# Two transfer queues instead of one for the first loads of a four-layer kernel

**Trace summary.** One profiled execution on the slowest core, in us unless ns is written; L12 is line 12 of the kernel. 1 busy time (PEld: TensorE's weight loads), 2 busy tenths in 40 slices (PEclk: granted clock), 3 DMA queues, 4 the chain that ended last, 5 costly groups with the idle time before them and its releaser, 6 DMA issues.

```text
span 957.7 us, 12315 instructions
## 1 busy us (share of the span) xinstructions
PE 953.8 (100%) x4238; PEld 790.5 (83%) x4238; DVE 674.4 (70%) x1012; ACT 536.2 (56%) x874; POOL 0.2 (0%) x4
## 2 busy tenths in 40 slices
PE   9999999999999999999999999999999999999998
PEld 8888888888888888888888888888888888888887
DVE  6887877778887667766665666766666767665655
ACT  6555555545666665546654555566545545665543
POOL 0000000000000000000000000000000000000000
PEclk9999999999999999999999999999999999999999
DMA  9622222224784431163503223534232235342211
GB/s 343 228 95 77 89 78 88 99 80 141 289 294 169 149 132 66 67 241 132 173 29 119 100 99 102 190 126 149 83 120 74 93 121 198 98 173 93 67 33 45
DMA packets 29917, 123.10 MB, mean 129 GB/s; under 512 B 4384, under 2 KB 5536, under 8 KB 29856
## 3 DMA queue, kind: packets, MB, share of 16 engines
q1 hardware_dynamic: 26544, 110.48, 32.8%
q10 hardware_dynamic: 3312, 11.85, 3.5%
HBM read 108.68 MB, written 13.63 MB: 128 GB/s over the span
## 4 chain that ended last, share of the span: by engine, by line
PE 99%; DMA 1%; SPq 0%; DVE 0%; issue 0%
PE ps_first L496 8%; PE ps_second L497 8%; PE ps_first L497 8%; PE ps_second L496 8%; PE ps_second L498 8%; PE ps_first L498 8%; PE ps_out L497 6%; PE ps_out L496 6%; PE ps_out L498 6%; PE ps_mix L496 5%; PE ps_mix L497 5%; PE ps_mix L498 5%; PE ps_mix L592 3%; PE ps_first L635 3%; PE ps_first L637 3%; PE ps_first L636 3%
## 5 line engine op out<-in xcount | busy, mean ns | idle before, releaser
L1055 ACT ACTIVATE hidden_hi<-hidden 128x512 fp32r<-128x512 f32 x160 | 101.3, 633 | 241.2 <-DVE hidden L1391 178.6
L1218 DVE TENSOR_TENSOR hidden_lo<-hidden,hidden_hi 128x512 fp32r<-128x512 f32 x224 | 154.5, 691 | 79.6 <-ACT hidden_hi L1055 72.2
L1218 DVE TENSOR_TENSOR ring_lo<-raw,ring_hi 128x768 fp32r<-128x768 f32 (+1 forms) x162 | 153.2, 946 | 13.3 <-ACT ring_hi L934 9.2
L1391 DVE SCALAR_TENSOR_TENSOR hidden<-ps_second,top_w,gated 128x512 f32<-128x512 f32 x128 | 96.0, 750 | 77.7 <-PE ps_second L498 76.7
L934 ACT ACTIVATE ring_hi<-raw 128x768 fp32r<-128x768 f32 x159 | 132.3, 832 | 0.0
L1044 ACT ACTIVATE gated<-ps_first 128x512 f32<-128x512 f32 x128 | 76.4, 597 | 57.3 <-PE ps_first L498 56.2
L496 PE MATMUL ps_first<-xs_hi,ring_hi 128*128 128x512 f32 x222 | 86.5, 389 | 0.0
L497 PE MATMUL ps_first<-xs_lo,ring_hi 128*128 128x512 f32 x222 | 86.4, 389 | 0.0
L498 PE MATMUL ps_first<-xs_hi,ring_lo 128*128 128x512 f32 x222 | 86.4, 389 | 0.0
L496 PE MATMUL ps_second<-xs_hi,ring_hi 128*128 128x512 f32 x222 | 86.4, 389 | 0.0
L497 PE MATMUL ps_second<-xs_lo,ring_hi 128*128 128x512 f32 x222 | 86.4, 389 | 0.0
(11 more groups left out here) (231 smaller groups left out, 1939.9 us busy)
## 6 DMA issues: line engine op xcount, KB each, us to landing
raw<-geglu_w_in SPq DMA_DIRECT2D x64, 768.0 KB, 4.3
sides<-sides_kept SPq DMA_DIRECT2D x30, 896.0 KB, 4.6
raw<-swiglu_w_in SPq DMA_DIRECT2D x15, 768.0 KB, 4.4
downs<-downs_kept SPq DMA_DIRECT2D x30, 256.0 KB, 4.6
sides_kept<-sides ACTq DMA_DIRECT2D x8, 896.0 KB, 3.6
out<-x SPq DMA_DIRECT2D x6, 512.0 KB, 4.8
x<-x_in SPq DMA_DIRECT2D x1, 2560.0 KB, 14.6
raw<-shared_w_in ACTq DMA_DIRECT2D x6, 384.0 KB, 5.5
```

Source lines behind the costliest of these rows:

```text
L1055: act.activation(hidden_hi[:, j % 2, :], hidden[:, j % 2, :], ACT.Copy).then_inc(hid_hi_done, 1)
L1218: return dve.tensor_tensor(out_lo, whole, hi.bitcast(F32), ALU.subtract)
L1391: last = dve.scalar_tensor_tensor(out=to, in0=second, scalar=top_w[:, b, k:k + 1], in1=gate, op0=ALU.mult, op1=ALU.mult)
```

**Old kernel.**

| what | value |
|---|---|
| time, median of 3 runs | 959.69 us (959.27 to 959.71) |
| the profiled execution's own time | 959.5 us |
| its span | 957.7 us |
| TensorE, PE in the profile | busy 953.8 us (100%) |
| VectorE, DVE | busy 674.4 us (70%) |
| ScalarE, ACT | busy 536.2 us (56%) |
| DMA, first 40 us | mean 338 GB/s; over the span 129 GB/s |
| issues by SyncE, from | mixing weights 0.72, identity 2.11, mask half 0 2.58, mixing weights 3.29, x of sample 0 4.40, mixing weights 5.59, mask half 1 6.29, first expert tile 8.20 us |
| issue by ScalarE | parameters 0.72 us |

**Reference program.**

```python
# x: (8, 512, 256), cond_8 = y: (8, 8)
# layer 0: a matrix mixed from 8, for each sample
masked_w = weight * mask[None, :, :]
w_bot = jnp.einsum('bg,got->bot', y, masked_w)
x = x + jnp.einsum('bnt,bot->bno', x, w_bot) + bias
# layer 1: one of 8 SwiGLU experts (argmax of y), hidden 512
hidden = jax.nn.silu(up) * gate
x = x + jnp.einsum('bsh,bdh->bsd', hidden, wd) + bd[:, None, :]
# layer 2: two of 8 GELU experts (top 2 of softmax(y)), weighted, and a shared one, hidden 1024
# layer 3: a base matrix and 8 low-rank pairs, weighted by y
```

**Patch.** SyncE's first loads are the six pieces of the mixing weights and nothing else. ScalarE issues the identity and mask half 0 once piece 0 has landed, and both halves of x of sample 0 and mask half 1 once piece 2 has landed; the latter stand behind its Exp for the softmax and the Silu that loads a function table. Nothing is computed in another way.

```diff
@@ block.sync
-            def load_mask(m):
-                columns = slice(m * P, (m + 1) * P)
-                sp.dma_start(mask[:, :, columns], mask_in[:, :, columns]).then_inc(mask_landed[m], 16)
-
-            for i in range(3):
+            for i in range(len(MIX_PIECES)):
                 load_mix_w(i)
-            sp.dma_start(eye[:, :], eye_in).then_inc(eye_landed, 16)
-            load_mask(0)
-            load_mix_w(3)
-            load_mix_w(4)
-            for c in range(CT):
-                sp.dma_start(x[:, 0, c, :], x_in[0, :, c, :]).then_inc(x0_landed[c], 16)
-            load_mix_w(5)
-            load_mask(1)
@@ block.scalar
+            def load_mask(m):
+                columns = slice(m * P, (m + 1) * P)
+                act.dma_start(mask[:, :, columns], mask_in[:, :, columns]).then_inc(mask_landed[m], 16)
+
             act.dma_start(params[:, :], params_in).then_inc(params_landed, 16)
+
+            act.wait_ge(mix_w_landed[0], 16)
+            act.dma_start(eye[:, :], eye_in).then_inc(eye_landed, 16)
+            load_mask(0)
 
             input_sample = act.alloc_register("input_sample")
...
             act.wait_ge(params_landed, 16)
             act.activation(table_warmer[:, :], params[:, 0:1], ACT.Silu)
+
+            act.wait_ge(mix_w_landed[2], 16)
+            for c in range(CT):
+                act.dma_start(x[:, 0, c, :], x_in[0, :, c, :]).then_inc(x0_landed[c], 16)
+            load_mask(1)
```

**Forecast.** The prediction took TensorE, busy for 100% of the span, to bound the kernel. Late x and mask, partly won back, made a net 1.8 us: 959.7 + 1.8 = 961.5 us, range 959.8 to 964.0.

**Effect.** The kernel needs nearly the same time, 0.34% more.

| | before | after |
|---|---|---|
| time, median of 8 runs each | 959.52 us (959.27 to 959.72) | 963.26 us (961.16 to 963.43) |
| ratio after to before | | 1.0034, 95% interval 1.0025 to 1.0042 |
| profiled execution: its own time, its span | 959.5 and 957.7 us | 963.3 and 961.5 us |
| mean granted TensorE clock of the span | 1.000 | 0.998 |

The kernel is slower by 3.7 us in the medians; the ratio and its interval are worked out from all runs. The eight executions of after fall in two parts: three at 961.2 to 962.4 us with a mean granted clock of 1.000, and five at 963.3 to 963.4 with 0.998. The profiled one is of the second sort.

A forecast was written before the change was run, and what follows sets the result against it.

The forecast's parts named there:

- What bounds the kernel, and that a shift of the first products is kept to the end: Whole span: TensorE is busy for 100% of it, so a shift of its first products lasts to the end.
- The gain of at most 0.7 us from mixing weights that come without waiting: First mixing products on TensorE: the wait for mixing weights goes away, 0.5 + 0.23, at most 0.7 us.
- Mask half 1 as the mask that costs: Second output half: mask half 1, issued last near 9.4 us, lands at 13.0 or later; VectorE used it at 12.59.
- x as the main cost, issued only after the Silu at 8.2 us: First sample's x: issued after the Silu, halves land at 11.8 and near 12.5 us; no slack covers 1.1 us.
- Some 0.3 us won back because the tile waits ready: After the late x and mask: some 0.3 us regained, as the expert tile is already there.
- The way to the other side, ScalarE's queue served ahead of SyncE's: Loads: x lands by 11.5 us, mask hidden, mixing products keep 0.7 us, time 959.2 us; no separate chance given.
- the sum of 1.8: Net loss forecast for the first 18 us, added to 959.7 us: late x and mask, less what is won back.

**Why the prediction was right in direction and range, and where it failed.**

It said 961.5 us, in 959.8 to 964.0. Measured were 963.26, in the range, near its upper end. It held "within 0.2%" the likeliest, with 0.54, and "slower by over 0.2%" for 0.42; the second came, at 0.34%, and with an interval of 0.25 to 0.42% it is clear of the first.

The main cause of the outcome: the loads that the first sample needs next, mask half 0 first of all, are issued later and behind all 2 MB of mixing weights. Mask half 0 landed at 10.6 us and not at 7.9; VectorE, which multiplies the first results by it, waited 3.20 us; TensorE stood still for 3.1 us, began the third quarter of its mixing products 2.11 us late, and ran at a granted clock of 0.54 behind the gap, which cost 1.61 us more. These two are the loss in the profiled execution. That lateness is the larger part of it is shown by issuing the same loads on the same second queue from 1.1 us on: 960.72 us, so 2.5 of 3.7 us come back. That a late mask half 0 is enough by itself is shown by moving it and the identity alone: 965.33 us. It is not the only load that is too late: with these two put back on SyncE's queue, and x and mask half 1 left on ScalarE's, TensorE's gap ahead of the third quarter was gone and the kernel still took 962.73 us. Not tested is what the expert's first tiles do to these loads: SyncE issued them at 6.90 us in place of 8.20, and from then on they share the transfer engines with them.

Step by step:

- **What bounds the kernel, and that a shift of the first products is kept to the end.** Right. The shift was 3.74 us at 22 us, and the spans differ by 3.8.
- **The gain of at most 0.7 us from mixing weights that come without waiting.** The waits were gone, and the second quarter began 0.95 us earlier (some 0.3 of it because the parameters happened to land earlier). That this comes from the change isn't shown: with dummy products in the gap, and the same transfers, the second quarter began at 7.11 us behind a wait of 0.17, and with mask half 1 alone moved, SyncE's earlier loads as before, it began at 6.76. Nothing of it reached the end: TensorE was only the sooner at the gap. SyncE reached its first expert tile 1.3 us earlier and not the 0.7 of the text.
- **Mask half 1 as the mask that costs.** This is the step that failed. The text followed mask half 1, issued last, and left out mask half 0, which had moved by the same diff. The issue of mask half 0 hangs on the landing of piece 0 of the mixing weights (3.8 us), and by 3.57 us SyncE had issued all six pieces. Issued at 4.18 us and with 5.3 us to landing, as before, that alone gives 9.5 us against the 8.00 at which VectorE began; the true time to landing was 6.4. Mask half 1 landed at 14.7 in the changed kernel and nobody waited for it there; moved alone it cost 0.7 us, with an interval that also holds a loss of nothing, though VectorE waited 1.16 us for it in the trace.
- **x as the main cost, issued only after the Silu at 8.2 us.** Half right. ScalarE issued x at 6.27 us, while its Exp was under way and ahead of the table load at 6.40, so the instruction order did not hold the issue back as computed. The landings, near 11.5 and 13.15 us, were close to the 11.8 and 12.5 forecast by luck: the issue was put 1.9 us too late, and the halves took 5.2 and 6.5 us from issue to landing and not the 3.6 of the smallest load. In the changed kernel the late third quarter covers them: ScalarE split x from 12.44 us on without a wait for it. That they would have cost by themselves is right: with x alone on ScalarE's queue the kernel took 962.20 us, 2.7 more.
- **Some 0.3 us won back because the tile waits ready.** Not seen: from the first layer-0 product to the second tile it was 5.79 us before and 5.81 after.
- **The clock.** The sum had no term for it. An idle TensorE was foreseen, but not that the products behind it would take 3.29 us in place of 1.86. With dummy products in the gap, and all transfers late as they were, the median fell from 963.26 to 962.07 us and no execution had a mean clock under 1.000. So the idle time lowers the clock, and by the medians that is 1.2 us, less than the 1.6 read off the trace; the two intervals overlap, so the clock is shown as a cause and its size in the median is not.
- **The way to the other side, ScalarE's queue served ahead of SyncE's.** It didn't happen in time: between 4 and 7.5 us the second queue moved no packet, though the identity was issued at 3.81. From 8.5 to 10.6 us it did move most of the bytes, and the first half of x landed near the 11.5 of that case; mask half 0 had by then cost its wait.

The range held by luck, for another reason than the one given: the wait for mask half 0 and the clock, both missing from the sum, added 3.7 us, and the waits for x and mask half 1, which made up the sum of 1.8, were covered by them.

**What to carry to other kernels.**

Gating a small load on the landing of a big one didn't make it come right behind the big one here: 2 MB had been issued meanwhile, and mask half 0, issued at 4.18 us, landed at 10.6. The landing that is waited for, the issue and the transfer are added up in the path, each with its own unsteadiness. Here the position in one queue set the order more cheaply than waits across two (959.5 against 963.3 us, or 960.7 with the second queue filled early and without waits). When several late loads feed one in-order chain, follow each one that the diff moves to its first reader, and expect that mending one uncovers the next: here mask half 0 with the identity, x, and mask half 1, each moved alone, lost 5.8, 2.7 and 0.7 us, and the whole change 3.7. And an idle gap on TensorE can have a second price behind it, here 1.6 us on top of 2.1.

**What the runs showed of the hardware.**

- ScalarE's issue of x went out at 6.27 us, while its Exp ran to 6.38 and ahead of the table load (6.40 to 7.68) and the Silu (7.69), which stand before it in the program. With x alone on that queue the issue came at 7.03, inside the table load (6.47 to 7.75) and ahead of the Silu at 7.76.
- Turns between the queues were not seen everywhere. With both queues filled from 1.1 us on, all of ScalarE's loads issued at once and without gates, from 3 to 6 us the packets were nearly equal in number (337 and 362), and in each us from 7 to 10 they were equal (71 and 70, 97 and 98, 113 and 113); but from 5 to 7 us ScalarE's queue moved more (246 against 147). In the changed kernel, with 2 MB on SyncE's queue ahead of the identity's issue at 3.81 us, the first packet of ScalarE's queue after that came between 7.5 and 8 us, and from 8.5 us on this queue moved most of the bytes (0.53 of 0.79 MB to 10.6 us). Why it was held back at first isn't settled by these runs.
- Five of eight executions of the changed kernel had a mean granted clock of 0.998 over the span, and three, which were 1 to 2 us faster, had 1.000. Only one, of the first sort, was profiled, so whether the gap was as long in the other three isn't known.
- Several short waits lowered the clock too: with x alone on ScalarE's queue TensorE's weight loads waited 0.37, 0.79, 0.43 and 1.07 us between 13.0 and 16.7 us, and the granted clock was 0.50 from 18 to 20 us.
